# Attention operands loaded by nine DMAs a batch with the pieces' rows outermost, and a routed group's statistics moved ahead of a gather on GpSimd

## The diff under test

The DRAM scratch gets nine slots a batch. The three key pieces fill slots 0 to 2, the three query pieces slots 3 to 5, the first query piece again slot 6, and slots 7 and 8 are zero; three DMAs store them. A half of the heads then gets its keys in one DMA (12 rows, each written three times in a row) and its queries in one (13 rows outermost, and for each the row of the same number in three slots that follow each other). The contraction has 39 filled rows in place of 26, within the same 64 partitions. The maxima are laid out by half of the heads, so that two DMAs put them in place of four. On GpSimd, the power for a routed group is taken before the step's first gather and no longer after it.

```diff
-    kq_dram = nc.dram_tensor("kq_pieces", [NB, 4, 2, HALF, S], BF16)
+    kq_dram = nc.dram_tensor("kq_pieces", [NB, 3 * PIECES, HALF, S], BF16)
...
-    KP, KM = 24, 26
+    BLOCK = PIECES * DH
+    KP = BLOCK * PIECES + 1
+    KM = KP + 2
+    Q0 = PIECES
...
     def pool_step(pool, s, sl):
...
-        if valid(s + 4):
-            pool_gather(pool, s + 4, 0)
         g, u = turn(s, 0)
         if u == 0:
             route["pool_rstd"](pool, GROUPS + g)
+        if valid(s + 4):
+            pool_gather(pool, s + 4, 0)
         if s > 0 and valid(s + 2):
             pool_rstd(pool, s + 2)
...
     def dve_m(dve, b):
-        nc.vector.tensor_copy(mp[:, :, 0, :], nm[:]).then_inc(m_step, 1)
+        high, low = (mp[:, :, 0:2, i * HH:(i + 1) * HH] for i in range(2))
+        least = nm[:].rearrange("p c (r h) -> p c r h", r=2)
+        nc.vector.tensor_copy(high, least).then_inc(m_step, 1)
         wait(dve, m_step, b + 1)
-        nc.vector.tensor_tensor(mp[:, :, 1, :], nm[:], mp[:, :, 0, :], ALU.subtract).then_inc(m_ready, 1)
+        nc.vector.tensor_tensor(low, least, high, ALU.subtract).then_inc(m_ready, 1)
...
     def sp_pieces(sp, b):
-        sp.dma_start(kq_dram[b, 0:3].rearrange("a i c t -> (i c) a t"), kqp[:]).then_inc(pieces_out, 16)
+        for at, i, n in ((0, 0, PIECES), (Q0, 1, PIECES), (Q0 + PIECES, 1, 1)):
+            sp.dma_start(kq_dram[b, at:at + n].rearrange("a c t -> c a t"),
+                         kqp[i * HALF:(i + 1) * HALF, 0:n, :]).then_inc(pieces_out, 16)
...
     def sp_operands(sp, b, sl):
         for r in range(2):
-            heads = slice(r * HH * S, (r + 1) * HH * S)
-            kq = kq_dram[b].rearrange("a i (d h) t -> a i d (h t)", d=DH)[:, :, :, heads]
             kv, qv = (half(t[sl], r).rearrange("p h t -> p (h t)") for t in (ka, qa))
-            at = 0
-            for n in (3, 2, 1):
-                sp.dma_start(kv[at:at + n * DH, :], kq[0:n, 0]).then_inc(ops_in, 16)
-                at += n * DH
-            at = 0
-            for piece, n in enumerate((3, 2)):
-                sp.dma_start(qv[at:at + n * DH, :], kq[piece, 1].unsqueeze(0).broadcast_to([n, DH, HH * S])).then_inc(ops_in, 16)
-                at += n * DH
-            rows = kq_dram[b].rearrange("a i (d h) t -> (a i d) (h t)", d=DH)[5 * DH:5 * DH + KM - at, heads]
-            sp.dma_start(qv[at:KM, :], rows).then_inc(ops_in, 16)
+            k, q = (kq_dram[b, at, r * HH:(r + 1) * HH] for at in (0, Q0))
+            row, slot = NH * S, HALF * S
+            keys = bass.AP(tensor=k.tensor, offset=k.offset, ap=[[row, BLOCK], [0, PIECES], [1, HH * S]])
+            queries = bass.AP(tensor=q.tensor, offset=q.offset, ap=[[row, BLOCK + 1], [slot, PIECES], [1, HH * S]])
+            sp.dma_start(kv[0:BLOCK * PIECES, :], keys).then_inc(ops_in, 16)
+            sp.dma_start(qv[0:KM, :], queries).then_inc(ops_in, 16)

     def sp_max(sp, b, sl):
-        for i in range(KM - KP):
-            for r in range(2):
-                at = NH * i + HH * r
-                sp.dma_start(half(qa[sl], r)[KP + i:KP + i + 1], mT[at:at + HH, :]).then_inc(m_in, 16)
+        for r in range(2):
+            sp.dma_start(half(qa[sl], r)[KP:KM], mT[r * NH:(r + 1) * NH, :]).then_inc(m_in, 16)
```

More of the change, by code:

```diff
@@ L1030, in pe_cols @@
             if h == 0:
-                wait(pe, m_in, 64 * (b + 1))
+                wait(pe, m_in, 32 * (b + 1))
             if not first(n, 2):
@@ L1044, in pe_rows @@
             if k == 0:
-                wait(pe, ops_in, 16 * 12 * (b + 1))
+                wait(pe, ops_in, 16 * 4 * (b + 1))
                 if first(b, 4):
@@ L1186, in act_mT @@
         if not first(b):
-            wait(act, m_in, 64 * b)
+            wait(act, m_in, 32 * b)
         nc.scalar.activation(mT[:], ps[0:2 * NH, MISC_B, 0:P].bitcast(BF16), ACT.Copy).then_inc(mT_copied, 1)
@@ L1192, in act_project @@
         if not first(b):
-            wait(act, pieces_out, 16 * b)
+            wait(act, pieces_out, 48 * b)
         nc.scalar.activation(kqp[:, 0, :], ps[:, misc_bank("project", b), 0:S], ACT.Copy).then_inc(p0_done, 1)
@@ L1442, in sp_operands @@
             wait(sp, cols_ready, NH * (b - 3))
-        wait(sp, pieces_out, 16 * (b + 1))
+        wait(sp, pieces_out, 48 * (b + 1))
         for r in range(2):
-            heads = slice(r * HH * S, (r + 1) * HH * S)
-            kq = kq_dram[b].rearrange("a i (d h) t -> a i d (h t)", d=DH)[:, :, :, heads]
             kv, qv = (half(t[sl], r).rearrange("p h t -> p (h t)") for t in (ka, qa))
-            at = 0
-            for n in (3, 2, 1):
-                sp.dma_start(kv[at:at + n * DH, :], kq[0:n, 0]).then_inc(ops_in, 16)
-                at += n * DH
-            at = 0
-            for piece, n in enumerate((3, 2)):
-                sp.dma_start(qv[at:at + n * DH, :], kq[piece, 1].unsqueeze(0).broadcast_to([n, DH, HH * S])).then_inc(ops_in, 16)
-                at += n * DH
-            rows = kq_dram[b].rearrange("a i (d h) t -> (a i d) (h t)", d=DH)[5 * DH:5 * DH + KM - at, heads]
-            sp.dma_start(qv[at:KM, :], rows).then_inc(ops_in, 16)
+            k, q = (kq_dram[b, at, r * HH:(r + 1) * HH] for at in (0, Q0))
[4 more added lines that the diff above has]
+            sp.dma_start(qv[0:KM, :], queries).then_inc(ops_in, 16)
     def sp_max(sp, b, sl):
         wait(sp, mT_copied, b + 1)
-        for i in range(KM - KP):
-            for r in range(2):
-                at = NH * i + HH * r
-                sp.dma_start(half(qa[sl], r)[KP + i:KP + i + 1], mT[at:at + HH, :]).then_inc(m_in, 16)
+        for r in range(2):
+            sp.dma_start(half(qa[sl], r)[KP:KM], mT[r * NH:(r + 1) * NH, :]).then_inc(m_in, 16)
     def sp_step(sp, s, sl):
@@ L1694, in program_act @@
             for b in range(g * NB // EARLY, (g + 1) * NB // EARLY):
-                act.dma_start(kq_dram[b, 3, 0, 0:3 * NH].rearrange("(n i) t -> n i t", i=2),
-                              no_rows[0:3 * NH // 2, :, 0:P].bitcast(BF16)).then_inc(kq_zeroed, 16)
+                act.dma_start(kq_dram[b, 2 * PIECES + 1:3 * PIECES].rearrange("a (n i) t -> (a n) i t", i=2),
+                              no_rows[0:HALF, :, 0:P].bitcast(BF16)).then_inc(kq_zeroed, 16)
         for part in range(min(LISTS)):
```

## The program it belongs to

```python
def attn(x, Wq, Wk, Wv, Wo, bo):
    left = x[..., :E // 2]
    q, k, v = ((left @ W.T).reshape(N, S, H, Dh) for W in (Wq, Wk, Wv))
    energy = jnp.einsum('nqhd,nkhd->nqkh', q, k)
    att = softmax(energy / scale, axis=2)
    return jnp.einsum('nqkh,nkhd->nqhd', att, v).reshape(N, S, E // 2) @ Wo.T + bo

def ffn(xt, gate_w, gate_b, w0, b0, w1, b1, w2, b2):
    top_v, top_i = top_k(xt @ gate_w.T + gate_b, 2)
    h0 = einsum('td,ehd->eth', xt, w0) + b0[:, None, :]
    h1 = einsum('td,ehd->eth', xt, w1) + b1[:, None, :]
    out_all = einsum('eth,edh->etd', h0 * silu(h1), w2) + b2[:, None, :]
    return (softmax(top_v) * take(out_all, top_i)).sum(1)

x = x + 0.5 * ffn(layernorm(x))
x = x + attn(layernorm(x))
x = x + 0.5 * ffn(layernorm(x))
```

## The kernel as it stood

| | |
|---|---|
| median of three runs | 663.46 us |
| profiled execution, its own time | 662.92 us |
| its span | 661.1 us |
| PE, DVE, ACT, POOL busy | 550.3, 417.8, 367.4, 373.7 us |
| attention, 205 to 480 us of the span: PE busy | 235.97 us |
| the same: granted TensorE clock from 205 to 262 us, and from 262 to 420 us | 0.73, 0.94 |
| `kq_pieces<-attn_kqp` | 16 DMAs of 192.0 KB |

### One profiled run, no edit

One profiled execution on the slowest core, in us unless ns is written; L12 is line 12 of the kernel. 1 busy time (PEld: TensorE's weight loads), 2 busy tenths in 40 slices (PEclk: granted clock), 3 DMA queues, 4 the chain that ended last, 5 costly groups with the idle time before them and its releaser, 6 DMA issues.

```text
span 661.1 us, 14606 instructions
## 1 busy us (share of the span) xinstructions
PE 550.3 (83%) x4465; PEld 374.5 (57%) x4465; DVE 417.8 (63%) x1578; ACT 367.4 (56%) x867; POOL 373.7 (57%) x458
## 2 busy tenths in 40 slices
PE   3449999999997687989898979989986999999940
PEld 3338888899894233334343434343434888989940
DVE  6937657334337777789797978969723744444426
ACT  2125445455552267687777767867782555655620
POOL 3777756841323655566878774624243677765650
PEclk9999999999998579799898989989996999999985
DMA  8776647675442211112222221111021475555529
GB/s 278 238 225 208 202 141 233 194 240 180 150 135 71 62 56 56 56 55 59 67 72 67 69 68 56 52 55 42 19 82 54 141 225 190 177 166 178 161 63 358
DMA packets 66155, 86.02 MB, mean 130 GB/s; under 512 B 11424, under 2 KB 46976, under 8 KB 66080
## 3 DMA queue, kind: packets, MB, share of 16 engines
q1 hardware_dynamic: 53312, 63.29, 30.2%
q0 software_dynamic: 8640, 17.97, 8.9%
q10 hardware_dynamic: 4128, 3.83, 1.7%
HBM read 31.85 MB, written 30.56 MB: 94 GB/s over the span
## 4 chain that ended last, share of the span: by engine, by line
PE 44%; DVE 11%; POOL 11%; issue 11%; SPq 11%; DMA 6%; ACT 5%; POOLq 0%; ACTq 0%; DVEq 0%
PE ps L722 19%; PE ps L736 9%; DVE attn_nm L1351 4%; PE ps L1066 3%; PE ps L1035 3%; POOL x_rows L468 3%; PE ps L711 2%; SPq L1450 2%; DMA experts_x<-x_rows 2%; POOL attn_yg L1259 2%; SPq L851 2%; SPq L1454 2%; POOL route_rstd L300 1%; ACT attn_pt L1169 1%; DMA attn_qa<-attn_mT 1%
## 5 line engine op out<-in xcount | busy, mean ns | idle before, releaser
L1351 DVE TENSOR_REDUCE attn_nm<-ps 128x2 f32<-128x512 f32 x256 | 167.3, 682 | 38.3 <-PE ps L1051 37.5
L1169 ACT ACTIVATE attn_pt<-ps 128x512 f32<-128x512 f32 x256 | 146.2, 594 | 54.4 <-PE ps L1035 52.5
L722 PE MATMUL ps<-experts_xT,experts_w 128*128 128x256 f32 x680 | 168.6, 392 | 0.0
L793 DVE SCALAR_TENSOR_TENSOR experts_act<-ps,route_cols,experts_silu 128x256 f32<-128x256 f32 x170 | 81.1, 483 | 135.1 <-ACT experts_silu L757 126.2
L468 POOL DMA_INDIRECT x_rows<-route_xn,route_rows x128 | 126.5, 988 | 69.4 <-issue 35.6
L722 PEld LDWEIGHTS ps<-experts_xT,experts_w 128*128 128x128 f32 x680 | 124.9, 194 | 14.7
L1035 PE MATMUL ps<-attn_qa,attn_ka 64*128 64x256 bf16 x512 | 100.5, 287 | 26.8 <-ACT attn_pt L1169 17.1
L757 ACT ACTIVATE experts_silu<-ps,route_cols 128x256 f32<-128x256 f32 x170 | 80.2, 473 | 74.3 <-PE ps L722 71.8
L1051 PE MATMUL ps<-attn_ka,attn_qa 64*128 64x256 bf16 x512 | 102.0, 297 | 9.5 <-DVE attn_nm L1351 6.7
L736 PE MATMUL ps<-w_table,experts_act 128*128 x680 | 99.7, 283 | 1.0 <-ACT experts_y_tokens L769 0.7
L829 POOL DMA_INDIRECT y_tokens<-experts_y_tokens,experts_to x78 | 74.7, 958 | 38.6 <-ACT experts_y_tokens L774 22.2
(11 more groups left out here) (173 smaller groups left out, 679.2 us busy)
## 6 DMA issues: line engine op xcount, KB each, us to landing
experts_w<-w_table SPq DMA_DIRECT2D x85, 256.0 KB, 2.8
experts_x<-x_rows SPq DMA_DIRECT2D x85, 132.0 KB, 2.2
y_rows<-experts_y_tokens SPq DMA_DIRECT2D x46, 128.0 KB, 2.2
x_rows<-no_rows SPq DMA_DIRECT2D x24, 132.0 KB
kq_pieces<-attn_kqp SPq DMA_DIRECT2D x16, 192.0 KB
x_rows<-route_xn,route_rows POOLq DMA_INDIRECT x128
second_y<-y_tokens SPq DMA_DIRECT2D x8, 256.0 KB, 7.0
second_y<-y_tokens ACTq DMA_DIRECT2D x8, 256.0 KB, 7.8
```

The lines of the kernel that those rows point to most:

```text
L722: mm = pe.matmul(ps[:, q % 2 * 2 + k, w * SLOTS:(w + 1) * SLOTS], m["w"][:, q % WR, at + k * P:at + (k + 1) * P], m["xT"][:, q % 2], start ...
L793: nc.vector.scalar_tensor_tensor(out=m["act"][:, q % 2, k], in0=ps[:, q % 2 * 2 + k, SLOTS:2 * SLOTS], scalar=route["col"](part, at, CH + ...
L1169: nc.scalar.activation(pt[:, g % 2, j, :], ps[:, SBK[h % 2], :], ACT.Exp, scale=SCALE).then_inc(exp_done, 1)
L1351: nc.vector.tensor_reduce(nm[:, qc, 2 * pair:2 * pair + 2], ps[:, SA[(UR * b + k) % len(SA)], :].rearrange("p (j t) -> p j t", t=S), AX.X, ...
```

## On the chip

Change in run time: -3.0%.

The changed kernel took 645.98 us (median of four runs, 642.22 to 646.80) beside 664.77 us for the kernel before, also a median of four: a ratio of 0.970, 95% interval 0.965 to 0.976. The profiled execution's span went from 661.1 to 644.2 us.

A forecast was written before the change was run, and what follows sets the result against it. The prediction took SyncE's queue to bound attention while the pipeline fills and GpSimd to bound it from 270 to 420 us. It summed 663.5 - 8 (DMAs) - 3 (group's power) = 652.5 us, range 644 to 661 us.

The forecast's parts named there:

- In the fill a turn gets 3.5 us shorter, and TensorE at a low clock and VectorE's reductions then bind it: Attention while the pipeline fills: fewer DMA issues save about 3.5 us a turn, with 8 us counted in all.
- the discount: Cut from at most 14 us to 8 us, as low-clock TensorE and VectorE's sixteen reductions would then bound the step.
- a ceiling of 14: At most 14 us from about 3.5 us a turn, in three turns of the fill and one near 424 us.
- up to 1 us: In the fill, cost of half as many operand rows again with the maxima queued behind them: up to 1 us.
- In the steady part the chain goes through GpSimd and SyncE has slack: Attention from 270 to 420 us: the chain goes through GpSimd, and SyncE's queue has slack.
- the two parts: The DMA changes in the fill, counted at 8 us, and the group's power before the gather, counted at 3 us.
- The group's power comes up to 1.67 us earlier, in four groups, and 3 us are left: Odd steps: power no longer waits behind a gather, up to 1.67 us over some four groups, 3 us after losses.
- GpSimd stands still for the variance and holds up the batch's own power: Way to slower: gather and batch's power later, 1.5 us in seven steps, 674 us; slower by over 1% had 0.07.

## Review

### Why the prediction was right in its direction and range, and which steps of it failed

**The result.** 652.5 us was forecast, within 644 to 661, and 645.98 us was measured: right direction, within the range, with a gain of 18.8 us where 11 were forecast. In the following, a turn is the time of one batch of attention, from one copy of the turned maxima on ScalarE to the next; the fill is the second to fourth turn of 15; the odd and even steps are those of the steady part behind it; and the power is the GpSimd operation that turns the variance of a routed group of tokens into its norm.

**The main cause.** Every batch of attention needs a series of DMAs that SyncE issues one after another: store, operand loads, maxima. The change shortens it from 12.4 to 8.3 us in a step of the steady part. In the kernel before, TensorE waited for the end of this series for 3.2, 1.3 and 2.0 us in the first three turns, and for 1.9 us in the one at 422 us; in the changed kernel these waits are 2.5, 0.2 and twice none. With only the DMAs changed the kernel took 651.15 us (ratio 0.984); with each operand load of the changed kernel cut in three, 12 loads of the same bytes for 4, it rose from 646.0 to 681.7 us when cut by rows, and to 694.8 us when cut by columns. The rest of the gain, 1.4% from the ratios 0.984 and 0.970, is the routed group's power ahead of the gather: it took 8.1 us out of three odd steps and cost 3.2 us in one even step. It is there only with the shorter series: alone it gave 663.11 us beside 662.95.

**"In the fill a turn gets 3.5 us shorter, and TensorE at a low clock and VectorE's reductions then bind it": the total was too low, and the reason given for the discount was wrong.** It counted 8 us for three turns of the fill and one near 424 us, against a ceiling of 14. Those four gave 10.1 us in the changed kernel (6.8 and 3.3), and 10.4 us with the DMAs alone (7.1 and 3.3). The first of the three gained only 1.3 us (15.76 to 14.47), just what its chain through the queue lost. There the loads and the first maxima took 4.2 us to issue in place of 9.6, and the two more stores took 1.3 us, both as forecast (though the 9.6 us were 15 issues and not 16, and one load took 0.8 us and not 0.7). The term that was mis-sized is the landing: the store and the maxima landed 1.6 and 1.3 us later, with half as many operand bytes again, where "up to 1 us" was allowed for both (with the whole of it the forecast's own terms leave 3.1 us a turn and not 3.5). The next two gained 3.8 and 1.7 us, since there the chain left the queue for TensorE and ScalarE, and TensorE's granted clock was 1.00 (2.4 GHz) where it had been 0.85 on average. TensorE's clock was taken as a cap that would stay; it rose when the stalls went, as the same 152 matmuls took 14.99 us of busy time before and 12.88 after. VectorE wasn't the bound either: it was busy 12.6 of 14.3 us. That 8 came as near to 10.1 as it did is in part luck, as the landing was put too low and the clock's share at nothing.

**"In the steady part the chain goes through GpSimd and SyncE has slack": this held only while GpSimd was slow.** SyncE did wait for the pieces, but ScalarE's stall of 2.5 us for the routed group's numbers had hidden that the maxima land hardly earlier than TensorE then comes to them. With the power moved alone, TensorE's waits for the maxima went from 9.1 to 13.9 us, the chain that ended last ran through SyncE's issues in three of the later turns, and the time didn't move. The queue isn't all of it: two even turns of that run grew by 2.2 and 2.4 us with at most 0.9 us of such waits, and in each a VectorE operation took 1.83 and 2.04 us where it had taken 0.69. With two DMAs of maxima for four on top of the power, the kernel took 657.09 us beside 663.43. The forecast added 8 and 3 us as if the two parts were independent; in fact the second is worth nothing alone, and about 1.4% on top of the first. How the loss of the power alone splits between the queue and the VectorE operation stays open.

**"The group's power comes up to 1.67 us earlier, in four groups, and 3 us are left": right mechanism, too small a size.** The odd steps lost more than the wait. ScalarE's wait for the group's numbers in the step at 318 us fell from 2.5 to 0.9 us, 1.6 us, near the 1.67 read from the rows; the turn became 2.2 us shorter, since the granted clock over it rose from 0.91 to 1.00 and TensorE's busy time fell from 15.64 to 14.26 us. Three such turns gave 6.5 us against the kernel before, and one even turn, at 358 us, took 2.7 us back. That leaves 3.8 us, near the 3 forecast, by a larger gain and a loss that was not foreseen.

**The sum.** Of the 16.9 us by which the profiled span fell, the first part gave 10.1 and the second 3.8; 2.7 us lie outside the 15 turns, where the forecast had no term, and 0.3 in the other turns. The profiled execution of the kernel before was itself 1.9 us below the median of 664.77.

**"GpSimd stands still for the variance and holds up the batch's own power": the way to slower didn't come about.** GpSimd did wait for that variance, 5.6 us in four times from 270 to 440 us, and in the step at 309 us the batch's own numbers came 3.9 us after the group's where they had come 1.3 us after them. But the step uses them later: ScalarE shows no wait for them in that stretch, after as before.

### What to carry to other kernels

When a queue issues a step's DMAs in series, count it as an engine: its issues are 0.4 to 0.9 us each here whether they move 4 KB or 156 KB, so larger loads that repeat rows can beat small exact ones, although the whole kernel then moved 4.45 MB more. The price is in the landing: with more bytes queued ahead, the last DMA of a series landed 3.04 us after its issue and not 1.77. Before adding up the gains of two parts, ask of each what waits next once its stall is gone; here the queue's series stood close behind ScalarE's stall, and the second part alone was worth nothing. A discount for a low clock should first ask whether the stall that is being removed is what lowers it.

### What the runs showed of the hardware

**The clock rose where a stall went, part by part.** With the DMAs changed alone, the granted clock of two turns of the fill went from 0.85 to 1.00, and that of the odd step with ScalarE's stall stayed at 0.91. With the power moved alone, the fill stayed at 0.85 and the odd step went to 1.00. A part of each gain is the clock's: in the fill, TensorE's busy time in the turn from 250.69 us fell by 2.1 us, for as many instructions.

**The time of an issue follows the shape more than the bytes.** A store of 192 KB took 0.40 us to issue, one of 96 KB with fewer partitions 0.62 us, a load of 144 KB 0.80 us, one of 48 KB cut by rows 0.61 us and one of 36 or 54 KB cut by columns 0.77 us; the last two are parts of that load of 144 KB. The Trainium skill ("DMA: Bandwidth & Descriptors", section "Issuing engines are not separate DMA queues") says that the sequencer's time to initiate a DMA is usually small relative to the DMA itself. In a series this case doesn't bear that out: in one turn of the fill the four loads and the first DMA of maxima took 4.2 us to issue (237.73 to 241.88 us), 0.72 to 0.86 us each, beside landings of 3.65 and 3.04 us.

**A VectorE operation ends with a GpSimd one.** The routed rows' operation on VectorE, 8 numbers a partition, takes 0.17 us in some steps, 0.69 in others, and 2.04 in the turn that became 2.7 us longer. One of the 0.69 us, in the kernel before, beside GpSimd:

```profile
343.40 0.73 POOL L1284 TENSOR_TENSOR x_tokens<-x_tokens,bo_sb 128x256 f32<-128x256 f32 x1 [1.10 <-ACT attn_xn L1175]
343.46 0.69 DVE L452 SCALAR_TENSOR_TENSOR route_rows<-route_top_f,route_place 128x8 uint32<-128x8 f32 x1
```

And the turn that became longer, in the kernel after:

```profile
366.05 2.04 DVE L452 SCALAR_TENSOR_TENSOR route_rows<-route_top_f,route_place 128x8 uint32<-128x8 f32 x1
366.32 0.73 POOL L1290 TENSOR_TENSOR x_tokens<-x_tokens,bo_sb 128x256 f32<-128x256 f32 x1
367.01 1.05 POOL L1272 TENSOR_TENSOR attn_yg<-attn_yg,route_w 128x512 f32<-128x512 f32 x1
```

The first ends at 344.15 us, GpSimd's at 344.13; the second at 368.09 us, GpSimd's second operation at 368.06. Both inputs of the VectorE operation are in SBUF, and the Trainium skill ("SBUF — State Buffer", section "SBUF: two separate sides") says that such an operation and a GpSimd operation that reads SBUF exclude each other for a whole instruction. The common ends agree with that, and in the kernel before so does the start, GpSimd's ahead of VectorE's; in the kernel after VectorE's recorded start is ahead of GpSimd's, which doesn't agree by itself. The operation of 2.04 us is on the chain that ended last. No run took either operation away, so that this costs the turn its 2.7 us is argued, not shown.
